# Statistics of the first normalisation in two halves of the tokens instead of one pass

**Profile.** How to read it: one execution, slowest core, us unless ns; L and a number is a source line. 1 busy time by engine, 2 the same in 40 slices (tenths; PEclk the granted TensorE clock), 3 DMA queues, 4 the chain that set the end, 5 groups by cost and what they waited for, 6 DMA issues and landing times.

```text
span 506.4 us, 8693 instructions
## 1 busy us (share of the span) xinstructions
PE 485.2 (96%) x2740; PEld 367.6 (73%) x2740; DVE 448.9 (89%) x956; ACT 245.2 (48%) x396; POOL 86.1 (17%) x80
## 2 busy tenths in 40 slices
PE   6999999998789999999999999999999999999996
PEld 6879899997566565555565555655588979999995
DVE  6689889989889989999999999999856789899987
ACT  3374444444766565545564655544401274444442
POOL 1233425390121000000000000000000033435310
PEclk9999999999999999999999999999999999999999
DMA  7932111000000000000000000000220002111002
GB/s 250 421 119 64 41 41 41 0 2 1 1 0 1 1 1 1 1 0 0 0 0 0 0 0 0 0 1 2 83 63 21 2 21 63 41 41 41 0 1 84
DMA packets 8520, 18.41 MB, mean 36 GB/s; under 512 B 1072, under 2 KB 2096, under 8 KB 8368
## 3 DMA queue, kind: packets, MB, share of 16 engines
q1 hardware_dynamic: 7776, 17.04, 9.6%
q10 hardware_dynamic: 720, 1.07, 0.6%
HBM read 17.06 MB, written 1.05 MB: 36 GB/s over the span
## 4 chain that ended last, share of the span: by engine, by line
PE 57%; DVE 28%; issue 10%; ACT 3%; DVEq 2%; DMA 1%; ACTq 0%
PE ps L249 15%; PE ps L251 14%; PE ps L250 14%; PE ps L676 6%; DVE psum_acc L1179 5%; PE ps L564 4%; DVE q_lo L1146 3%; DVE x L1026 3%; DVE qu L1140 2%; DVE pr L1160 2%; PE ps L572 2%; DVE pr L1156 1%; DVE rs L1123 1%; PE ps L541 1%; DVE psum_acc L1176 1%
## 5 line engine op out<-in xcount | busy, mean ns | idle before, releaser
L809 ACT ACTIVATE pr<-ps 128x1024 f32<-128x1024 f32 (+1 forms) x96 | 77.1, 812 | 92.0 <-PE ps L251 91.3
L1026 DVE SCALAR_TENSOR_TENSOR x<-ps,g_now,x 128x256 f32<-128x256 f32 x256 | 106.0, 476 | 14.9 <-PE ps L251 14.7
L335 POOL TENSOR_TENSOR w_hi<-w_raw,ones 128x512 fp32r<-128x512 f32 x28 | 29.7, 1061 | 341.7 <-DVE g L1011 265.6
L249 PE MATMUL ps<-w_hi,m_hi 128*128 128x256 f32 x288 | 82.4, 286 | 3.5 <-DVE m_lo L966 3.3
L250 PE MATMUL ps<-w_lo,m_hi 128*128 128x256 f32 x288 | 81.5, 283 | 0.0
L251 PE MATMUL ps<-w_hi,m_lo 128*128 128x256 f32 x288 | 81.4, 283 | 0.0
L564 PE MATMUL ps<-pr,vv 128*64 128x512 f32 (+3 forms) x384 | 73.9, 500 | 3.8 <-DVE pr L1160 2.6
L731 ACT ACTIVATE mm<-ps 128x512 f32<-128x512 f32 x72 | 43.1, 598 | 63.0 <-PE ps L251 59.2
L737 ACT CAST m_hi<-mm 128x512 fp32r<-128x512 f32 x72 | 44.7, 621 | 54.2 <-PE ps L251 53.8
L966 DVE TENSOR_TENSOR m_lo<-mm,m_hi 128x512 fp32r<-128x512 f32 x72 | 65.2, 906 | 6.1 <-ACT m_hi L737 5.3
L249 PE MATMUL ps<-q_hi,kk_hi 128*128 128x512 f32 (+2 forms) x160 | 64.4, 402 | 1.9 <-DVE q_lo L1146 1.2
(11 more groups left out here) (120 smaller groups left out, 745.4 us busy)
## 6 DMA issues: line engine op xcount, KB each, us to landing
w_raw<-in_ffn SPq DMA_DIRECT2D x34, 256.0 KB, 2.6
wo<-in_wo SPq DMA_DIRECT2D x1, 2048.0 KB, 13.2
out<-x SPq DMA_DIRECT2D x8, 128.0 KB, 1.8
x<-in_x ACTq DMA_DIRECT2D x2, 256.0 KB, 4.4
x<-in_x SPq DMA_DIRECT2D x2, 256.0 KB, 4.2
w_raw<-in_ffn ACTq DMA_DIRECT2D x2, 256.0 KB, 4.0
uq<-in_uq SPq DMA_DIRECT2D x1, 512.0 KB, 5.4
uk<-in_uk SPq DMA_DIRECT2D x1, 512.0 KB, 6.1
```

The costliest lines, as they stand in the source:

```text
L249: nc.tensor.matmul(o, ah, bh, start=start, stop=False, skip_group_check=True)
L335: nc.gpsimd.tensor_tensor(w_hi[:, slot, :], w_raw[:, slot, :], ones[:, 0:1].to_broadcast([P, EW]), ALU.mult).then_inc(w_cut[f], 1)
L809: nc.scalar.activation(pr[:, s % NPB, :, 0:w], scores_of(s), ACT.Exp, scale=SCALE).then_inc(exp_done, 1)
L1026: nc.vector.scalar_tensor_tensor(out=x[:, t, :], in0=unit_out(m, b), scalar=0.5 if j is None else g_now[:, t, j:j + 1], in1=x[:, t, :], op ...
```

**Starting point.**

- median of 3 runs: 509.99 us (508.32 to 510.08)
- profiled execution, time: 508.42 us
- profiled execution, span: 506.4 us
- TensorE matmul busy: 485.2 us (96%)
- VectorE busy: 448.9 us (89%)
- ScalarE busy: 245.2 us (48%)
- GpSimd busy: 86.1 us (17%)
- TensorE granted clock, mean: 0.998

**Computes.**

```python
def _layernorm(x, axis=-1, eps=1e-05):
    m = jnp.mean(x, axis=axis, keepdims=True)
    v = jnp.var(x, axis=axis, keepdims=True)
    return (x - m) / jnp.sqrt(v + eps)

x = x + 0.5 * ffn(_layernorm(x), ...)    # 2 shared experts, 16 routed ones (top 2 by softmax gate)
x = x + attn(_layernorm(x), ...)         # causal, 16 heads, rotary part
x = x + 0.5 * ffn(_layernorm(x), ...)
```

**Modification.** The statistics, the aggregation and the inverse deviation of tiles 0 to 3 are made first, alone. Those of tiles 4 to 7 are made after `w_lo` of expert 1, just before the second half is normalised. The subtraction that makes `m_lo` of expert 0 leaves `ffn` and is put inside the inverse deviation of the second half, after the first of its three Newton steps.

```diff
@@ in ffn(f), VectorE
                 def low(n, m):
                     hidden_low(f, n, m)
 
-                if f == 0:
-                    low(0, 0)
                 low(1, 1)
                 norm_low(2 * f, HT, NT)
                 accumulate(1, 0, FIRST[1][1])
@@ the start of VectorE's program
-            statistics(0, range(NT), lambda t: ve.wait_ge(x_in_s[t // 2], 16))
+            def loaded(t):
+                ve.wait_ge(x_in_s[t // 2], 16)
+
+            statistics(0, range(HT), loaded)
             normalise_tokens(0, 0)
             weight_low(0)
             norm_low(0, 0, HT)
             weight_low(1)
+            statistics(0, range(HT, NT), loaded, lambda: hidden_low(0, 0, 0))
             normalise_tokens(0, 1)
             ffn(0, {2 * RING - 3: first_tiles_of_attention, 2 * RING - 2: first_norm_of_attention})
```

**Estimate beforehand.** TensorE, busy for 96% of the span, was taken to set the time after the first 22 us. Of 1.68 us removed from the early chain some 0.4 would reach the end: 509.6 us, range 508.2 to 510.4.

**Outcome.** Run time stayed within half a per cent, down by 0.26%.

The changed kernel took 508.88 us (median of 22 runs, 507.79 to 509.47), the kernel before in the same sessions 509.95 us (22 runs, 508.32 to 511.42). The ratio is 0.9974, 95% interval 0.9964 to 0.9983: faster by about 1.3 us by the ratio, 1.07 us by the medians. The profiled execution of the changed kernel took 508.86 us with a span of 506.7 us, which is longer than the profiled span before (506.4 us), though the kernel is the faster one. Both readings have to be explained.

A forecast was written before the change was run, and what follows sets the result against it.

The forecast's parts named there:

- Removed work: Head of the early chain: statistics and aggregation of four tiles leave, 1.68 us; first-half `xn` starts at about 8.66 us.
- Most of it lost at once, behind ScalarE's weights: ScalarE's three weight casts hold the token casts until 11.04 us (11.28 before); first up product gains about 0.8 us.
- The second half's transposes wait for `xn`: In the first experts, TensorE's transposes wait for `xn`, end near 20.1 us; expert 1's down product starts near 20.3.
- The size: At the kernel's end: of 1.68 us removed some 0.4 us are left, giving 509.6 us.
- The way to a slower end: Early chain with `xT_lo` still ending at 13.66 us: expert 1's `m_lo` 0.4 us late, 510.4 us; slower: chance 0.02.

**Why the prediction was right in its range, and which steps missed.**

**The main cause.** The change lets the first expert products start sooner, and about 0.6 us of that reaches the end. The lead of TensorE's work over the kernel before is 0.62 us at 20 us; in an execution whose clock stays full it is 0.53 us at the last instructions, with a span of 505.8 us against 506.4. With TensorE's idle at 134 to 138 us filled by two unread matmuls in both kernels, the medians still differ by 0.58 us. The rest of the measured gain, some 0.5 us, was not in the forecast; it goes with TensorE's clock (below).

**Removed work: right.** The statistics and aggregation of four tiles were to leave the head, 1.68 us. `xn` of the first half started 1.56 us sooner (8.78 us, forecast 8.66): what stayed was a little longer than half, 1.41 us of statistics and 0.38 us of aggregation where halves of the old ones are 1.36 and 0.32, and 0.27 us instead of 0.17 for the first small instruction behind them.

**Most of it lost at once, behind ScalarE's weights: right.** The token casts were forecast from 11.04 us and began at 10.89, directly behind the third weight cast, which itself waited for its load. The up product gained 0.95 us (12.76 against 13.71 us; forecast 0.8).

**The second half's transposes wait for `xn`: this step failed.** The forecast had TensorE's transposes of the second half wait for the normalised tokens and end near 20.1 us, and the down product of expert 1 start near 20.3 (20.62 before). In fact they ran from 19.16 to 20.25 us without idle, since the last tile was normalised at 19.25 us, and the down product of expert 1 started at 20.00, its `m_lo` made by 19.85. The limit lies one step earlier, in a wait that the forecast did not have: it counted the subtraction that makes `m_lo` of expert 0 as 0.69 us of VectorE's time only. The down product of expert 0 waited 0.22 us for it, because VectorE reached it only at 16.07 us, after statistics, aggregation and the first Newton step. So the 0.95 us became 0.61 at the start of that product (16.82 against 17.43 us), and this is the lead that TensorE keeps. The gain was set by where the subtraction stands, not by when the tokens are ready: with the subtraction moved back behind the second half's normalisation and nothing else changed, TensorE waited 2.71 us there, the kernel's last instructions came 1.72 us later than in the kernel before, and the kernel took 511.69 us.

**The size: too small.** Forecast was a gain of 0.4 us, the lead is 0.53 to 0.62 us, and the measured ratio of 0.9974 stands for 1.3 us; 509.6 us was forecast, 508.88 measured. Over all runs of the two unchanged files (105 of the kernel before, 34 of the changed one) the means are 509.82 and 508.70 us, 1.12 us apart (95% interval by resampling 0.82 to 1.41). That the time still fell within the range of 508.2 to 510.4 us is in part luck: about half of the gain comes from the clock, which the forecast did not have in its sum.

The runs' mean granted clocks show where this other half sits (83 runs of the kernel before and 34 of the changed one have theirs on record):

| mean granted clock of the run | kernel before: runs, mean time | changed kernel: runs, mean time |
|---|---|---|
| 0.998 to 1.000 | 23, 508.55 us | 13, 507.98 us |
| 0.995 to 0.997 | 29, 509.72 us | 20, 509.13 us |
| under 0.995 | 31, 510.85 us | 1, 509.47 us |

At the same clock the changed kernel is 0.57 and 0.59 us faster, which is about the lead; the rest is that it has hardly any run of the third row. One half-clock stretch behind the idle at 134 to 138 us is seen in both kernels: it cost 1.02 us in one profile of the changed kernel and 1.27 us in one of the kernel before, executions of the second row. With two matmuls filled into that idle, the kernel before took 508.68 us with no run over 509.68, no run of either kernel fell under 0.997, and the difference between the medians was 0.58 us. This points to that idle for both lower rows. It is not proved: the interval of the filled pair's means (0.18 to 1.11 us) would allow most of the 1.12 us too, and the filled kernels also had two wider warming matmuls in place of four. Two other causes found no support. With TensorE kept busy ahead of the first transposes, high runs were still there (510.40 us, 4 of 8 runs over 510.3 us); with 1.51 us of idle left there and the later idle filled, they were gone. With VectorE's program lengthened to that of the changed kernel, the kernel before took 509.83 us. Why the changed kernel so rarely has a run of the third row is open: no profile shows such a run.

**The way to a slower end** (`xT_lo` not sooner) did not come: it started 0.95 us sooner.

The Trainium skill's page "TensorE: Matmul & The Clock Gate" (Part 1: The HAM clock gate) says that the clock has two states, half and full, that half is the default, and that activity releases it. The same section of the Trainium skill says that the point at which the clock switches varies from run to run. The traces here agree: windows that lie within one level read 0.50 or 1.00, and the same file had the stretch in one execution and none in the next.

**What to carry to other kernels.**

Cutting work from the head of a serial chain pays only up to the next thing that was already late: here 1.56 us sooner became 0.95 behind a weight load and 0.61 behind one subtraction. When work is moved behind other work in an engine's program, look for the small instruction in its queue that another engine waits for, and slot it into the moved block, early enough for that engine; that was worth 2.25 us here. And when two profiles disagree with the medians, compare the lead stage by stage, and the runs at like mean clock, before explaining anything: 0.6 us of lead was hidden under 1.0 us lost in one clock stretch 120 us later.

**What the runs showed of the hardware.**

A half-clock stretch at the same place of the same program comes and goes between executions: granted clock 0.50 in 138 to 140 us in one execution of the changed kernel, 1.00 in another, with TensorE busy for 1.05 and 1.01 us in the 2 us before. With that idle filled by two matmuls of 512 columns (1.02 us each, results unread), and two wider warming matmuls in place of four, the kernel before went from 509.67 to 508.68 us.

A load of program seems to delay a store. With five more warming matmuls at the start one more load fell into the last microseconds, one store issue took 1798 ns instead of some 430, and the span grew by 1.3 us although the last matmul kept its time (502.15 against 502.13 us). Both kernels with the filled idle show such a load too, and a store issue of 1797 and 1532 ns; in the seven traces without that load no store issue took more than 453 ns.
